# Three of the eight image rows of every window summed by accumulating DMAs instead of engine additions

## The diff under test

Image rows 4, 5 and 6 no longer have a place of their own on chip. SyncE loads rows 0, 7, 1, 3 and 2; when row 2 has landed, GpSimd issues a DMA that reads row 4 from HBM and adds it to row 2, likewise row 5 onto 3 and row 6 onto 1. Two additions on VectorE are left, row 3 and then row 2 onto row 1. A tile then takes five row slots, and there are four tile buffers. w1 has a staging buffer of its own and is loaded, with w2, between the tiles 1 and 2. The scheduler's assumed durations are changed throughout, and so can be the order of the stages on every engine; its tuning offsets stay as they were.

```diff
-XBUFS = 3
+XBUFS = 4
-LOAD_ORDER = (0, 7, 1, 3, 2, 4, 5, 6)
-STAGE_TILE, STAGE_ROW = 1, POOL // 2
-ROW_PLAN = ((1, 3), (2, 4), (1, 5), (1, 2), (1, 6))
-ROW_AFTER = {2: (0,), 3: (1, 2), 4: (3,)}
+LOAD_ORDER = (0, 7, 1, 3, 2)
+SLOT = {0: 0, 1: 1, 7: 2, 2: 3, 3: 4}
+SLOTS = len(SLOT)
+SUMMED = ((1, 6), (3, 5), (2, 4))
+ROW_PLAN = ((1, 3), (1, 2))
...
-POOL_ROWS = frozenset({(0, 0), (1, 1), (1, 2), (1, 4), (2, 2), (3, 2), (3, 3), (4, 1), (4, 3), (4, 4), (5, 0), (5, 1), (5, 3), (6, 3), (7, 1), (7, 4)})
...
+    put("DMA", 8300, 0, "load_consts")
+    for t in range(TILES + 1):
+        if t < TILES:
+            for r in LOAD_ORDER:
+                after = [("stat_T", t - XBUFS, STAT_ORDER[-1])] if t >= XBUFS else []
+                put("DMA", 2110 if t or r != LOAD_ORDER[0] else 4100, 0, "load_x", t, r, after)
...
+            for r, _ in SUMMED:
+                put("DMA", 2110, 0, "load_sum", t - 1, r, [("issue_sum", t - 1, r)])
+        if t == 1:
+            for e in range(NE):
+                put("DMA", 1900, 0, "load_w", 0, e)
...
+            for r, _ in SUMMED:
+                put("POOL", 1100, w - 9, "issue_sum", t, r, [("load_x", t, r)])
             for r, (dst, src) in enumerate(ROW_PLAN):
...
+                put("DVE", 1225, w, "rows", t, r, [("load_sum", t, dst), ("load_sum", t, src)])
...
                 for c in range(COL_ADDS):
-                    put("POOL", (956, 417, 417)[c], w, "cols", t, (j, c),
+                    put("POOL", (1000, 460, 460)[c], w, "cols", t, (j, c),
...
-                put("DVE", 1200, w, "products", g, (k, t), [("dft", g, (k, t))])
+                put("DVE", 1480, w, "products", g, (k, t), [("dft", g, (k, t))])
...
-        xb = sb("xb", [P, XBUFS, POOL, ROW])
-
-        w1_stage = xb[:, STAGE_TILE, STAGE_ROW:POOL, :].rearrange("p r n -> p (r n)")\
-            .rearrange("p (e h) -> p e h", e=NE)
+        xb = sb("xb", [P, XBUFS, SLOTS, ROW])
+
+        w1_stage = sb("w1_stage", [P, NE, HID])
...
                 for r in rows:
-                    eng.dma_start(xb[:, t % XBUFS, r, :],
-                                  row[t * IMG:(t + 1) * IMG, :, r].rearrange("b i j c -> (b i) j c"))\
+                    eng.dma_start(xb[:, t % XBUFS, SLOT[r], :], image_row(t, r))\
                         .then_inc(x_row[t % XBUFS][r], XROW)
...
-            for t in range(1, XBUFS):
-                load_rows(t, LOAD_ORDER)
-
-            eng.wait_ge(S["stat_transposed"], 3 * (STAGE_TILE + 1))
+            load_rows(1, LOAD_ORDER)
             for e in range(NE):
                 eng.dma_start(w1_stage[:, e, :], w1[:, e, :]).then_inc(w1_loaded[e], 16)
...
+            for t in range(2, TILES):
                 load_rows(t, LOAD_ORDER)
...
-            if n in ROW_AFTER:
-
-                for before in ROW_AFTER[n]:
-                    eng.wait_ge(row_sum[b][before], use)
+            if n:
+                eng.wait_ge(row_sum[b][n - 1], use)
             else:
-                eng.wait_ge(x_row[b][dst], XROW * use)
-            if src > 2:
-                eng.wait_ge(x_row[b][src], XROW * use)
-            eng.tensor_tensor(xb[:, b, dst, :], xb[:, b, dst, :], xb[:, b, src, :], ALU.add).then_inc(row_sum[b][n], 1)
+                eng.wait_ge(x_sum[b][dst], XROW * use)
+            eng.wait_ge(x_sum[b][src], XROW * use)
+            d, a = xb[:, b, SLOT[dst], :], xb[:, b, SLOT[src], :]
+            eng.tensor_tensor(d, d, a, ALU.add).then_inc(row_sum[b][n], 1)
...
-                if stage == "rows":
-                    add_rows(eng, g, k)
+                if stage == "issue_sum":
+                    b, use = g % XBUFS, g // XBUFS + 1
+                    eng.wait_ge(x_row[b][k], XROW * use)
+                    eng.dma_start(xb[:, b, SLOT[k], :], image_row(g, dict(SUMMED)[k]), accum_op=ALU.add)\
+                       .then_inc(x_sum[b][k], XROW)
```

More of the change, by code:

```diff
@@ L85, in columns @@
     return GROUP_TILES[g] * P + (CLS_COLS if g == 0 else 0)
-POOL_ROWS = frozenset({(0, 0), (1, 1), (1, 2), (1, 4), (2, 2), (3, 2), (3, 3), (4, 1), (4, 3), (4, 4), (5, 0), (5, 1), (5, 3), (6, 3), (7, 1), (7, 4)})
 SHIFT = {"out_stats": 2, "conv": 2, "cols": -30, "out_norm": 5, "confs": 2, "stat_T": -10, "split_hi": 5,
     "affine": -20, "scale": -2, "split_lo": -5, "add": -5, "rows": 2, "stat_copy": -30,
-    "cls_ffn2": -10, "rows_pool": -20, "base": -10, "conf_T": -10, "base_add": -20, "bias": -30,
+    "cls_ffn2": -10, "base": -10, "conf_T": -10, "base_add": -20, "bias": -30,
     "proj": 10}
-PATIENCE = {"rows": 300, "rows_pool": 300, "cols": 300, "conv": 600, "ffn1": 300, "ffn2": 300, "scale": 300,
+PATIENCE = {"rows": 300, "cols": 300, "conv": 600, "ffn1": 300, "ffn2": 300, "scale": 300,
     "split_hi": 300, "split_lo": 300, "cls_ffn2": 300, "out_stats": 1000, "out_norm": 300, "top2": 600,
@@ L121, in old @@
         return (stage, g, k) if g >= 0 else None
[L124 to L136, removed]
+    put("DMA", 8300, 0, "load_consts")
[4 more added lines that the diff above has]
+                put("DMA", 2110 if t or r != LOAD_ORDER[0] else 4100, 0, "load_x", t, r, after)
         if t == 0:
             put("DMA", 1400, 0, "load_mixer")
+        else:
+            for r, _ in SUMMED:
[3 more added lines that the diff above has]
+                put("DMA", 1900, 0, "load_w", 0, e)
     first = -20
@@ L164, in stage_graph @@
         for t in range(GROUP_START[g], last_t + 1):
+            for r, _ in SUMMED:
+                put("POOL", 1100, w - 9, "issue_sum", t, r, [("load_x", t, r)])
             for r, (dst, src) in enumerate(ROW_PLAN):
[L166 to L171, removed]
+                put("DVE", 1225, w, "rows", t, r, [("load_sum", t, dst), ("load_sum", t, src)])
+            total = ("rows", t, ROW_ADDS - 1)
             for j in STAT_ORDER:
                 for c in range(COL_ADDS):
-                    put("POOL", (956, 417, 417)[c], w, "cols", t, (j, c),
+                    put("POOL", (1000, 460, 460)[c], w, "cols", t, (j, c),
                         [total] if j == 1 else [("load_x", t, STAT_ROW[j])])
@@ L179, in stage_graph @@
                     after.append(("stat_copy", t, STAT_ORDER[i - 1]) if i else ("stat_copy", t - 1, STAT_ORDER[-1]))
-                put("PE", 330, w - 9, "stat_T", t, j, after)
+                put("PE", 340, w - 9, "stat_T", t, j, after)
                 after = [("stat_T", t, j)]
@@ L183, in stage_graph @@
                     after.append(("conv", g - 1, CONV_PARTS[-1]))
-                put("ACT", 371, w - 9, "stat_copy", t, j, after)
+                put("ACT", 490, w - 9, "stat_copy", t, j, after)
         for part in CONV_PARTS:
@@ L187, in stage_graph @@
             need = STAT_ORDER[max(v for c, v in CONV_NEEDS.items() if c <= lo) - 1]
-            put("DVE", (hi - lo) * (128 + 123 * nt), w + 0.4, "conv", g, part,
+            put("DVE", (hi - lo) * (215 + 130 * nt), w + 0.4, "conv", g, part,
                 [("stat_copy", last_t, need), ("cls_start", 0, 0), old("pool", g - 1)])
         w = urgency - 10
-        put("DVE", 70 + 135 * nt, w, "pool", g, 0, [("conv", g, CONV_PARTS[-1]), old("proj", g - 1)])
+        put("DVE", 160 + 133 * nt, w, "pool", g, 0, [("conv", g, CONV_PARTS[-1]), old("proj", g - 1)])
         put("PE", 110 * nt, w, "pool_T", g, 0, [("pool", g, 0), old("xn", g - 1)])
-        put("ACT", 50 + 107 * nt, w, "h0", g, 0, [("pool_T", g, 0), old("h1", g - 1)])
+        put("ACT", 175 + 107 * nt, w, "h0", g, 0, [("pool_T", g, 0), old("h1", g - 1)])
         put("PE", 860 * nt, w, "proj", g, 0,
             [("pool", g, 0), old("conf_copy", g - 1), old("base_add", g - 1)])
-        put("DVE", 280 * nt + 400, w, "stats0", g, 0, [("h0", g, 0), old("base", g - 1)])
-        put("POOL", 300 + 164 * nt, w, "std0", g, 0, [("stats0", g, 0)])
+        put("DVE", 350 * nt + 430, w, "stats0", g, 0, [("h0", g, 0), old("base", g - 1)])
+        put("POOL", 500 + 110 * nt, w, "std0", g, 0, [("stats0", g, 0)])
         for t in range(nt):
-            put("ACT", 570, w, "xp", g, t, [("std0", g, 0), ("proj", g, 0), old("h1", g - 1)])
+            put("ACT", 690, w, "xp", g, t, [("std0", g, 0), ("proj", g, 0), old("h1", g - 1)])
         for k in range(STAGES):
@@ L204, in stage_graph @@
                     [("y", g, (k - 1, t))] if k else [("xp", g, t), ("load_mixer", 0, 0), ("cls_rest", 0, 0)])
-                put("DVE", 1200, w, "products", g, (k, t), [("dft", g, (k, t))])
+                put("DVE", 1480, w, "products", g, (k, t), [("dft", g, (k, t))])
                 put("PE", 430, w, "idft", g, (k, t), [("products", g, (k, t))])
[L207 to L210, removed]
+                put("DVE", 284, w, "y", g, (k, t), [("idft", g, (k, t))])
+        put("DVE", 750 + 650 * nt, w, "h1", g, 0, [("y", g, (STAGES - 1, nt - 1)), old("affine", g - 2)])
+        put("POOL", 400 + 550 * nt, w, "std1", g, 0, [("h1", g, 0)])
+        put("ACT", 60 + 415 * nt, w, "xhat", g, 0, [("std1", g, 0), old("xhat_T", g - 1)])
```

(49 more changed lines are left out.)

## What the kernel has to compute

```python
# x: (128, 64, 64, 128) f32.  Depthwise 3x3 convolution, then mean over 8x8 windows -> 64 tokens an image
y = lax.conv_general_dilated(x, conv_w, (1, 1), [(1, 1), (1, 1)], ..., feature_group_count=C) + conv_b
h = lax.reduce_window(y, 0.0, lax.add, (1, 8, 8, 1), (1, 8, 8, 1), 'VALID') / 64
h = concat(cls_tok, h)
h = h + attn(layernorm(h))      # three spectral (FFT) filter stages over the tokens, causal
h = h + moe(layernorm(h))       # 8 experts, 128 -> 512 -> 128, gelu, the best 2 of 8 weighted
# moe ends in a layer norm; output (128, 65, 128)
```

## Where the time went without the edit

| | before |
|---|---|
| time, median of 3 runs | 295.41 us (293.04 to 297.46) |
| profiled execution, slowest core | span 290.1 us (cores 283.5 to 290.1) |
| busy: TensorE, VectorE, GpSimd, ScalarE | 215.9, 187.0, 175.9, 118.5 us |
| HBM read | 39.11 MB |
| granted TensorE clock, median of the cores of each die | 0.908 and 0.905 |

### Its profile

The page is one execution under the profiler, slowest core; times in us unless marked ns, Lnnn a source line. Parts: engine busy times, 40 slices in busy tenths (PEclk is TensorE's granted clock), DMA queues, the critical chain, the costliest instruction groups (busy, mean ns, idle before and its releaser), DMA issues.

```text
span 290.1 us, 4689 instructions; the slowest of 8 cores (283.5 to 290.1 us)
## 1 busy us (share of the span) xinstructions
PE 215.9 (74%) x1573; PEld 193.7 (67%) x1573; DVE 187.0 (64%) x518; ACT 118.5 (41%) x324; POOL 175.9 (61%) x210
## 2 busy tenths in 40 slices
PE   0587073866597879827899886875799999999990
PEld 0267071755496778617778885864689889989990
DVE  0216998479983599998948989999996333331000
ACT  0240011122566511134444446535515964576760
POOL 3269756977656697987897969935502451214423
PEclk9999665999759989975999999799999999999998
DMA  2999999999979976999999950000000000000000
GB/s 81 232 243 233 242 243 238 244 222 218 264 193 263 248 210 166 245 243 250 247 251 257 254 139 2 1 0 2 19 0 2 0 3 18 2 1 2 18 1 9
DMA packets 15384, 39.94 MB, mean 138 GB/s; under 512 B 2784, under 2 KB 4864, under 8 KB 15360
## 3 DMA queue, kind: packets, MB, share of 16 engines
q1 hardware_dynamic: 14144, 39.11, 55.7%
q10 hardware_dynamic: 1216, 0.53, 0.9%
HBM read 39.11 MB, written 0.53 MB: 137 GB/s over the span
## 4 chain that ended last, share of the span: by engine, by line
DVE 20%; PE 20%; SPq 18%; DMA 18%; POOL 9%; issue 6%; ACT 5%; ACTq 1%; POOLq 0%; DVEq 0%
PE bank L666 20%; DMA xb<-in_x 18%; DVE pooled L1090 11%; SPq L510 10%; POOL xb L595 3%; SPq L524 3%; ACT hid L837 3%; DVE xb L553 3%; POOL xb L553 2%; SPq L515 2%; SPq L525 2%; ACTq L975 1%; DVE prod L1165 1%; DVE prod L1157 1%; POOL ot L578 1%
## 5 line engine op out<-in xcount | busy, mean ns | idle before, releaser
L837 ACT ACTIVATE hid<-bank,b1s 128x256 f32<-128x256 f32 (+2 forms) x160 | 58.0, 433 | 53.9 <-PE bank L666 48.9
L1090 DVE SCALAR_TENSOR_TENSOR pooled<-stat,coef,pooled 128x252 f32<-128x252 f32 (+5 forms) x115 | 68.3, 654 | 0.0
L666 PE MATMUL bank<-w2s,hid 128*128 128x128 f32 x512 | 67.9, 282 | 0.2 <-ACT scaled L837 0.2
L666 PEld LDWEIGHTS bank<-w2s,hid 128*128 128x128 f32 x512 | 63.3, 197 | 1.7 <-issue 1.5
L595 POOL TENSOR_TENSOR xb<-xb 128x128 f32<-128x128 f32 (+1 forms) x72 | 53.6, 751 | 9.1 <-DMA xb<-in_x 3.9
L652 POOL TENSOR_TENSOR acc<-acc,scaled 128x256 f32<-128x256 f32 (+1 forms) x40 | 25.7, 643 | 48.3 <-ACT scaled L837 47.2
L553 POOL TENSOR_TENSOR xb<-xb 128x1024 f32<-128x1024 f32 x16 | 38.2, 2391 | 15.5 <-DMA xb<-in_x 8.5
L666 PE MATMUL bank<-xn_hi,w_hi 128*128 128x256 f32 (+1 forms) x128 | 40.5, 316 | 6.4 <-DVE xn_lo L1183 4.2
L553 DVE TENSOR_TENSOR xb<-xb 128x1024 f32<-128x1024 f32 x24 | 33.8, 1414 | 14.2 <-DMA xb<-in_x 13.9
L666 PE MATMUL bank<-xn_lo,w_hi 128*128 128x256 f32 (+1 forms) x128 | 37.1, 290 | 0.0
L666 PE MATMUL bank<-xn_hi,w_lo 128*128 128x256 f32 (+1 forms) x128 | 37.0, 289 | 0.0
(11 more groups left out here) (129 smaller groups left out, 308.6 us busy)
## 6 DMA issues: line engine op xcount, KB each, us to landing
xb<-in_x SPq DMA_DIRECT2D x64, 512.0 KB, 20.6
xb<-in_w SPq DMA_DIRECT2D x8, 256.0 KB, 7.7
w2s<-in_w SPq DMA_DIRECT2D x8, 256.0 KB, 7.6
out_dram<-ot ACTq DMA_DIRECT2D x6, 64.0 KB, 2.2
hid<-in_w_proj SPq DMA_DIRECT2D x1, 256.0 KB, 5.4
hid<-in_pe_mats SPq DMA_DIRECT2D x1, 256.0 KB, 5.2
hid<-in_w_filt SPq DMA_DIRECT2D x1, 192.0 KB, 5.4
dft_sb<-in_dft SPq DMA_DIRECT2D x1, 128.0 KB, 15.6
```

The lines of the kernel that those rows point to most:

```text
L666: return nc.tensor.matmul(o, lhsT, rhs, start=start, stop=stop)
L837: return nc.scalar.activation(o, i, f, **kw)
L1090: V.scalar_tensor_tensor(out=dst, in0=src, scalar=coef[:, a, b:b + 1], in1=dst, op0=ALU.mult, op1=ALU.add).then_inc(s, 1)
```

## Measured

Run time went up by 4.0%.

The changed kernel takes 307.9 us (303.5 to 309.7 over four runs), against 294.95 us for the kernel before; the ratio is 1.040, with a 95% interval of 1.023 to 1.057. It is slower, by about 13 us by the medians and 12 by the ratio. The profiled execution took 307.35 us with a span of 305.0 us. The forecast was 286 us, range 274 to 306.

The account below looks back on a forecast made before the run. It took DMA to bound the kernel until about 170 us, then a backlog on VectorE and TensorE. Gains of 8 and 3 us on engines and 2 on loads, less 3 to 4, gave about 9 off 295.4: 286 us, range 274 to 306.

Parts of the forecast that it names:

- the forecast gain: Whole kernel: about 9 us off 295.4; faster by over 2% was given 0.52.
- Loads at the old rate, the accumulating third near the rate of the rest: DMA loads until about 170 us: same bytes, 240 to 253 GB/s, accumulating transfers running near the others' rate.
- the slow case: Accumulating transfers take twice the engine time: 51 us more, loads end at 210, about 315 us; slower by over 2% 0.25.
- The 2 us to be gained on loads by the fourth buffer: Last tiles' loads: a fourth buffer lets them start a little sooner, worth 2 to 4 us, 2 in the sum.
- Two whole-row additions a tile in place of five give VectorE 11 to 14 us less: VectorE's row additions: 24 become 16, 33.8 us become 20 to 22.5, some 8 us of it in the full stretch.
- GpSimd has about 14 us less: GpSimd: loses 38.2 us of additions, gains 24 issues taken at 1 us each; its column sums come earlier.
- The weights ahead of tile 2 delay group 1 by 15 us while VectorE has slack: Loads before tile 2: expert weights come first and delay the second group some 15 us, while VectorE has slack.
- GpSimd's standing still costs 3 us: GpSimd's in-order queue: it stands still when a row it must follow has not landed, 3 us lost.
- the term of 3 us: The loss set against the gain, for weights ahead of tile 2 and GpSimd standing still: 3 us.
- the gain: 8 us from VectorE and 3 from GpSimd: Between 100 and 205 us: work taken from VectorE and what it waits for shortens the end, 8 and 3 us.

## Afterwards

### Why the prediction was wrong

The main cause: the change loads the expert weights, 4 MB, ahead of tile 2. That tile's rows then land late, the fixed orders of all engines are built around it, and with the weights put behind tile 2 again, in the program and in the scheduler, the kernel took 296.5 us in place of 307.9: 11.4 of the 13 us by the medians, and by the ratios to the kernel before (1.040 and 1.013) some 8 of 12 us. That explains the slowdown; the forecast gain was missing besides, and the last point is about that.

- Loads at the old rate, the accumulating third near the rate of the rest: held until 140 us. From 20 to 140 us the core read 224 to 240 GB/s before and 230 to 250 after, in windows of 40 us. The accumulating transfers took 1.31 times the engine time of plain ones, and not the double that the slow case had priced at 51 us. The 2 us to be gained on loads by the fourth buffer did not come: GpSimd issued the last tile's accumulating DMAs only from 169.4 us on, and the reading ended near 182 us in place of 172.
- Two whole-row additions a tile in place of five give VectorE 11 to 14 us less: the row additions gave 13.0 us, in the range, and the whole engine 32.5 us. The convolution terms took 533 ns in place of 654, 14.4 us in all, while GpSimd no longer made its 16 whole-row additions. The work was gone, and no time with it: VectorE had more idle time, waiting.
- GpSimd has about 14 us less: its work on whole rows changed by 38.2 us of additions taken away and 21.9 us of issues put in, 16.3 us less. The issues, however, also waited 31.0 us for rows to land.
- The weights ahead of tile 2 delay group 1 by 15 us while VectorE has slack, and GpSimd's standing still costs 3 us: this is the step that failed. The convolution of group 1 started 43 us later (109.7 for 66.3 us), TensorE fell to 6.9 busy of 20 us between 60 and 80, at a granted clock of 0.50, its lower level, and the term of 3 us measured 11.4 by the medians, 8 by the ratios. The mistake was to price a delay by the engine it reached first. VectorE's slack did cover its own work; but TensorE's was moved to the end, where no engine has slack: 116.8 us of it stood after 170 us, in place of 99.3. The late start itself was mostly made up (group 3's convolution began at 176.4 us, 173.2 before); TensorE's undone work was not.
- How late rows became 43 us: the first accumulating DMA for tile 2 could be issued at 79.4 us, and at 55.5 with the weights behind tile 2, 24 us and not 15. GpSimd waited 15.8 us at the first issue for tile 2 and held up group 0's second normalisation, whose inputs were ready at 74.3 us and which ran at 82.0 (70.2 before), so group 0's experts came later; and tile 2's second addition stood on VectorE behind the output statistics of group 0, at 107.5 us. Both are places in a static order. With SyncE's load order alone put right the kernel took 310.1 us, with the other engines' orders alone put right 313.3 us, and only with both 296.5.
- What else was tried: with plain copies in place of the accumulating DMAs, so that three of the eight rows replace others and are not added, the kernel took 302.8 us (ratio 1.039, 1.014 to 1.063). The accumulation is not the main cause; the 5 us between the medians are not settled by the ratios. With the old durations in the scheduler it took 305.5 us (1.043), so these are not the main cause either; a part of 3 to 4 us is open, since 16 of its 40 core spans, those with the higher granted clock, have a median of 295.2 us for the changed kernel's 298.8.
- The second step that failed is the gain: 8 us from VectorE and 3 from GpSimd, because what shortens the end was taken to be work taken from VectorE. With the weights put back the kernel took 296.5 us, ratio 1.013 (0.992 to 1.035), no different from before by that interval, though VectorE was busy for 161.1 us in place of 187.0. It is TensorE that fills the end of that kernel: 29.5 and 29.6 of 30 us from 200 and from 230 us (27.3 and 28.8 before), and 42% of the chain that ended last, in place of 20%. It had 109.4 us of TensorE work after 170 us, 10 more than before, and a granted clock of 0.67 between 60 and 100 us where the kernel before had 0.87. Why that work comes later even with the weights in place stays open; the four buffers, the fewer additions on GpSimd and the new order were not taken apart there. One other order was tried, which pictured the accumulating DMAs as landing right behind their tile, and took 310.9 us.

### What to carry to other kernels

Where every engine works in a fixed order, moving one load moves all that stands behind it on every engine; price it at the engine that sets the end, by how much of its work slides into the last stretch, and not by the slack of the engine that waits first. Change the load order and the engine orders together, and look at each in-order queue for a wait that stands ahead of urgent work of another group. A DMA that an engine must issue after another has landed adds two things to that queue: the wait ahead of it, and a landing time that grows with what is already queued (11.6 us here beside plain loads, 6.4 for the last three without, for a transfer reckoned at 2.1).

### What the hardware showed that was not expected

An accumulating DMA of 512 KB into on-chip memory cost 1.31 times the DMA engine time of a plain one (65.0 against 49.8 us for 12.58 MB), with the core's rate not lower while all loads ran: 230 to 250 GB/s from 20 to 140 us, in windows of 40 us, for 224 to 240 before. Its issue held GpSimd for 920 ns, against 563 ns for the plain one from the same queue.

VectorE's convolution terms, with the same operands, took 654 ns with GpSimd adding whole rows beside them and 533 ns without. The line of the kernel before:

```profile
L1090 DVE SCALAR_TENSOR_TENSOR pooled<-stat,coef,pooled 128x252 f32<-128x252 f32 (+5 forms) x115 | 68.3, 654 | 0.0
```

The Trainium skill ("SBUF — State Buffer", section "Who interferes with whom") says that a VectorE instruction with two SBUF inputs contends with a GpSimd instruction that reads SBUF. This case's traces agree: the term reads two SBUF operands, and it became shorter by 121 ns when GpSimd's busy time in reading additions fell by 38.2 us. Within the kernel before, three terms of 128x252 took 0.40 us each from 79.1 us on, with GpSimd idle, and five took 1.00 us each from 194.3 us on, the first of them beside one of GpSimd's whole-row additions. No run took that load away alone.
